# Banded attention on eight cores: the weighted sums over eight places of the TensorE array, and the next q projection ahead of them

**Trace summary.** One profiled execution on the slowest core, in us unless ns is written; L12 is line 12 of the kernel. 1 busy time (PEld: TensorE's weight loads), 2 busy tenths in 40 slices (PEclk: granted clock), 3 DMA queues, 4 the chain that ended last, 5 costly groups with the idle time before them and its releaser, 6 DMA issues.

```text
span 371.3 us, 11063 instructions; the slowest of 8 cores (369.2 to 371.3 us)
## 1 busy us (share of the span) xinstructions
PE 311.0 (84%) x4370; PEld 265.6 (72%) x4370; DVE 275.7 (74%) x522; ACT 202.7 (55%) x425; POOL 144.1 (39%) x111
## 2 busy tenths in 40 slices
PE   0086635137979999999999999999999999999997
PEld 0074434125967778988889888898888988889886
DVE  0097668599777898877686876868768687788895
ACT  0099999698437556365362643626346173460660
POOL 1010010010013997827447283562936639253011
PEclk9999975556798999999999999999999999999999
DMA  7999999999980310404133040441404314061006
GB/s 188 324 342 362 342 332 346 316 331 333 333 264 19 101 58 2 104 14 116 45 72 98 20 116 25 93 90 28 115 4 114 77 42 114 3 171 56 7 4 171
DMA packets 23075, 52.82 MB, mean 142 GB/s; under 512 B 1136, under 2 KB 18288, under 8 KB 22256
## 3 DMA queue, kind: packets, MB, share of 16 engines
q1 hardware_dynamic: 23024, 52.12, 46.8%
HBM read 43.72 MB, written 8.39 MB: 140 GB/s over the span
## 4 chain that ended last, share of the span: by engine, by line
PE 64%; DMA 16%; issue 8%; DVE 5%; SPq 3%; ACT 3%; DVEq 0%; ACTq 0%
PE ring L436 44%; DMA stat_ring<-in_x_rest 11%; PE ps_y L436 11%; PE ps_o L436 8%; DMA unit_mine<-in_unit 5%; SPq L387 3%; PE ring L453 1%; ACT x_raw L752 1%; ACT w_lo L768 1%; DVE prob L1208 1%; DVE v_sb L1169 1%; DVE total L1204 1%; DVE probT L1215 0%; DVE peak L1133 0%; DVE score L1128 0%
## 5 line engine op out<-in xcount | busy, mean ns | idle before, releaser
L436 PE MATMUL ring<-xT,w_hi 128*128 128x512 f32 x384 | 122.5, 403 | 0.2 <-DVE v_sb L1169 0.2
L436 PEld LDWEIGHTS ring<-xT,w_hi 128*128 128x128 f32 x384 | 70.1, 189 | 20.9 <-issue 4.8
L1025 DVE BATCH_NORM_STATS2 lane_stat<-stat_ring 128x6 f32<-128x256 f32 (+1 forms) x214 | 60.1, 365 | 33.0 <-DMA stat_ring<-in_x_own 20.3
L436 PE MATMUL ring<-xT,w_lo 128*128 128x512 f32 x192 | 75.0, 397 | 0.0
L956 POOL TENSOR_TENSOR xT<-x_centred,xT 128x1024 fp32r<-128x1024 f32 x15 | 35.9, 2396 | 79.7 <-ACT xT L793 79.1
L848 ACT ACTIVATE oT<-ps_o 128x1024 fp32r<-128x1024 f32 x14 | 14.4, 1028 | 81.3 <-PE ps_o L436 81.3
L952 POOL TENSOR_SCALAR x_centred<-x_raw,neg_mean 128x512 f32<-128x512 f32 x30 | 54.7, 1830 | 5.6 <-DVE xT L1099 5.6
L819 ACT ACTIVATE q_apart<-ring,bq 64x512 f32<-64x512 f32 x62 | 42.1, 681 | 2.1 <-PE ring L436 1.4
L453 PE MATMUL ring<-unit_mine,stat_ring 128*128 128x128 f32 x128 | 20.9, 301 | 25.9 <-DMA unit_mine<-in_unit 18.8
L436 PE MATMUL ps_y<-wo_hi,oT 128*128 128x256 f32 x224 | 42.6, 282 | 0.0
L436 PEld LDWEIGHTS ring<-xT,w_lo 128*128 128x128 f32 x192 | 36.1, 188 | 8.8 <-issue 0.3
(11 more groups left out here) (123 smaller groups left out, 449.7 us busy)
## 6 DMA issues: line engine op xcount, KB each, us to landing
stat_ring<-in_x_rest SPq DMA_DIRECT2D x3, 4096.0 KB, 24.3
stat_ring<-in_x_own SPq DMA_DIRECT2D x2, 4096.0 KB, 22.6
x_raw<-in_x_own SPq DMA_DIRECT2D x16, 512.0 KB, 6.3
out<-x_raw SPq DMA_DIRECT2D x13, 512.0 KB
stat_ring<-in_x_rest SPq DMA_DIRECT2D x3, 2048.0 KB, 22.2
stat_ring<-in_x_rest SPq DMA_DIRECT2D x12, 512.0 KB, 22.5
out<-x_raw SPq DMA_DIRECT2D x5, 256.0 KB
w_in<-in_w_in_t SPq DMA_DIRECT2D x1, 512.0 KB, 13.7
```

Of the source, the lines that this page charges most:

```text
L436: return pe.matmul(o, l, r, start=start, stop=stop)
L1025: last = dve.bn_stats(lane_stat[:, u, g].rearrange("p e s -> p (e s)"), slot(piece)[:, :, first:first + GS])
```

**Starting point.**

| | us |
|---|---|
| time, median of 3 runs | 372.63 (372.24 to 372.85) |
| span of the profiled execution, slowest core | 371.3 |
| TensorE (PE) busy | 311.0 (84%) |
| VectorE (DVE) busy | 275.7 (74%) |
| ScalarE (ACT) busy | 202.7 (55%) |
| GpSimd (POOL) busy | 144.1 (39%) |

**Task.**

```python
def _L0_conv_ref(x, w_in, b_in, w_out, b_out, band):     # band = 16
    B, T, F, C = x.shape
    H = NUM_HEADS                                        # 4
    D = C // H
    x2 = x.reshape(B * T, F, C)
    qkv = x2 @ w_in.T + b_in
    q, k, v = jnp.split(qkv, 3, axis=-1)
    ...
    scores = jnp.einsum('bhid,bhjd->bhij', q, k) / jnp.sqrt(jnp.asarray(D, x.dtype))
    keep = jnp.abs(i - j) <= band
    scores = jnp.where(keep, scores, -jnp.inf)
    attn = jax.nn.softmax(scores, axis=-1)
    out = jnp.einsum('bhij,bhjd->bhid', attn, v)
    out = out.transpose(0, 2, 1, 3).reshape(B * T, F, C)
    y = out @ w_out.T + b_out
    return y.reshape(B, T, F, C)

x = x + _L0_conv_ref(_gn(x), ...)                        # _gn: 32 groups, statistics over rows, tokens and the group's channels
```

**Change tried.** Only the main loop's sums change their places; the last two pairs keep four. A pair's second row uses, for each head, the other column half, so that heads and rows together cover eight places. The outputs lie in four banks: `ps_o` and the two banks of `ps_y`. Each row is now a ring of its own: its x gets its own margin of 16 tokens, k is projected unshifted and `k_sb` gets cleared margins. The second row's heads come out with their halves exchanged, so it is projected with a copy of the output weights whose partition halves are exchanged. `weigh_rows` waits until the output projection of the pair before has been taken out of `ps_y`. TensorE's order becomes scores of t, q of t+1, sums of t-1, k of t+1. The orders of the main loops of ScalarE and VectorE are as they were.

```diff
-        xT = sb("xT", [P, 2, 2, KH, HALO + RING + LINE], F32R)
+        xT = sb("xT", [P, 2, 2, KH, TOGETHER, HALO + SEQ], F32R)
...
-        k_sb = sb("k_sb", [P, KH, RING])
+        k_sb = sb("k_sb", [P, KH, HALO + RING + HALO])
...
-        ps_o = psum("ps_o", [P, KH, RING])
-        ps_y = psum("ps_y", [P, TOGETHER, RING])
+
+        ps_oy = psum("ps_oy", [P, KH + TOGETHER, RING])
+        ps_o, ps_y = ps_oy[:, 0:KH], ps_oy[:, KH:KH + TOGETHER]
...
+        def o_by_rows(t):
+
+            if t == LAST - 1:
+                return ps_o, heads_out(t)[:, 0], heads_out(t)[:, 1]
+            hi, lo = (oT[:, part].rearrange("p k (s q) -> p s k q", s=TOGETHER) for part in range(2))
+            return ps_oy[:, :, 0:SEQ].rearrange("p (s k) q -> p s k q", s=TOGETHER), hi, lo
...
+            def turn_over_w_out():
+
+                sp.wait_ge(wo_high_made, 1)
+                sp.wait_ge(wo_split, 1)
+                for src, dst in ((wo_hi, wo_hi_other), (wo_lo, wo_lo_other)):
+                    sp.dma_start(dst[0:D].bitcast(F32), src[D:2 * D].bitcast(F32)).then_inc(wo_other_in, 16)
+                    sp.dma_start(dst[D:2 * D].bitcast(F32), src[0:D].bitcast(F32)).then_inc(wo_other_in, 16)
...
             def weigh_pair(t):
-                for n in PAIR_BLOCKS:
...
-                    for h in range(HEADS):
-                        c, k = h % 2, h // 2
-                        lanes = slice(QB * h, QB * (h + 1))
-                        last = mm(window(ps_o[D * c:D * (c + 1), k], (QB * (n - 1)) % RING, 2 * QB),
-                                  v_sb[lanes, t % 2, n],
-                                  window(probT[lanes, t % 2], (KB * n - QB) % (KB * NB), 2 * QB),
-                                  start=n == PAIR_BLOCKS[0], stop=n == PAIR_BLOCKS[-1])
...
+            ROW_KEYS = (*range(0, HB, 2), *range(1, HB, 2))
+
+            def weigh(o, t, s, m, h, c, opens=True, closes=True):
+
+
+                lanes = slice(QB * h, QB * (h + 1))
+                probs = probT[lanes, t % 2, HB * KB * s:HB * KB * (s + 1)]
+                return mm(window(o[D * c:D * (c + 1)], (QB * (m - 1)) % SEQ, 2 * QB),
+                          v_sb[lanes, t % 2, HB * s + m], window(probs, (KB * m - QB) % (HB * KB), KB),
+                          start=opens and m == ROW_KEYS[0], stop=closes and m == ROW_KEYS[-1])
+
+            def weigh_rows(t):
+
+                pe.wait_ge(p_turned, TOGETHER * (t + 1))
+                if t >= 1:
+
+                    pe.wait_ge(y_kept, TOGETHER * t)
+                for m in ROW_KEYS:
+                    for s in range(TOGETHER):
+                        for h in range(HEADS):
+                            last = weigh(ps_oy[:, KH * s + h // 2, 0:SEQ], t, s, m, h, (h + s) % 2)
+                last.then_inc(o_done, 1)
...
                 scores(t)
+                project_q(t + 1)
                 if t >= 1:
-                    weigh_pair(t - 1)
-                project_q(t + 1)
+                    weigh_rows(t - 1)
                 project_k(t + 1)
...
-                act.activation(heads_out(t)[:, 0], ps_o[:], ACT.Identity).then_inc(ohi_made, 1)
+                weighed, high, _ = o_by_rows(t)
+                act.activation(high, weighed, ACT.Identity).then_inc(ohi_made, 1)
```

More of the change, by code:

```diff
@@ L68, in banded_attention @@
     HALO = BAND
-    LINE = 16
+    TOKENS, KEYS = slice(HALO, HALO + SEQ), slice(0, SEQ)
     GS = C // GROUPS
@@ L199, in banded_attention @@
         x_centred = sb("x_centred", [P, KH, RING])
+        wo_hi_other = sb("wo_hi_other", [P, KH, C], F32R)
+        wo_lo_other = sb("wo_lo_other", [P, KH, C], F32R)
         ring = psum("ring", [P, 2 * KH, RING])
-        ps_o = psum("ps_o", [P, KH, RING])
-        ps_y = psum("ps_y", [P, TOGETHER, RING])
+        ps_oy = psum("ps_oy", [P, KH + TOGETHER, RING])
+        ps_o, ps_y = ps_oy[:, 0:KH], ps_oy[:, KH:KH + TOGETHER]
         ps_bias = ps_y[:, 0, 0:C]
@@ L248, in banded_attention @@
         wo_split = sem("wo_split")
+        wo_other_in = sem("wo_other_in")
         bq_made = sem("bq_made")
@@ L267, in banded_attention @@
         v_turned = sem("v_turned")
+        margins_cleared = sem("margins_cleared")
         apart_cleared = sem("apart_cleared")
@@ L310, in last_weighed @@
             return (ring[:, QV], ps_o)[s][:, :, 0:SEQ]
+        def o_by_rows(t):
[3 more added lines that the diff above has]
+            return ps_oy[:, :, 0:SEQ].rearrange("p (s k) q -> p s k q", s=TOGETHER), hi, lo
         def heads_out(t):
-            return xT[:, 0, :, :, HALO:HALO + RING] if t == LAST - 1 else oT[:]
+            spare = xT[:, 0].rearrange("p h k s c -> p h k (s c)")
+            return spare[:, :, :, 0:RING] if t == LAST - 1 else oT[:]
         def projected(t, u, n):
@@ L407, in store @@
                 sp.dma_start(out_pairs[:, t], residual_of(t)).then_inc(y_out, 16)
+            def turn_over_w_out():
[4 more added lines that the diff above has]
+                    sp.dma_start(dst[D:2 * D].bitcast(F32), src[0:D].bitcast(F32)).then_inc(wo_other_in, 16)
             for t in range(LAST):
                 load_residual(t)
+                if t == 1:
+                    turn_over_w_out()
                 if t == LAST - 1:
@@ L533, in three, with by_rows @@
                 return mm(o, l_lo, r_hi, start=False, stop=k == KH - 1)
+            def by_rows(ap):
+                return ap.rearrange("p (s c) -> p s c", s=TOGETHER)
             def turned_product(t, bank, m, tokens):
@@ L538, in turned_product @@
                 for k in range(KH):
-                    last = three(ring[:, bank], w_hi[:, k, cols], w_lo[:, k, cols],
-                                 xT[:, h, 0, k, tokens], xT[:, h, 1, k, tokens], k)
+                    last = three(by_rows(ring[:, bank]), w_hi[:, k, cols], w_lo[:, k, cols],
+                                 xT[:, h, 0, k, :, tokens], xT[:, h, 1, k, :, tokens], k)
                 return last
@@ L546, in part @@
                 def part(keys, w, h, start=False, done=None):
-                    tokens = slice(0, RING) if keys else slice(HALO, HALO + RING)
                     for k in range(KH):
@@ L554, in part @@
                             cols = slice(C * keys + P * m, C * keys + P * (m + 1))
-                            last = mm(ring[:, KH * keys + m], w[:, k, cols], xT[:, 0, h, k, tokens],
+                            last = mm(by_rows(ring[:, KH * keys + m]), w[:, k, cols], xT[:, 0, h, k, :, TOKENS],
                                       start=start and k == 0, stop=done is not None and k == KH - 1)
@@ L561, in project_first @@
                 pe.wait_ge(w_high_made[1], KH)
-                pe.wait_ge(first_wrapped[0], 1)
                 part(1, w_hi, 0, start=True)
@@ L569, in project_first @@
                 part(0, w_hi, 1, done=q_done)
-                pe.wait_ge(first_wrapped[1], 1)
                 part(1, w_hi, 1, done=k_done)
@@ L578, in project_q @@
                 for m in tiles:
-                    turned_product(t, QV.start + m, m, slice(HALO, HALO + RING)).then_inc(q_done, 1)
+                    turned_product(t, QV.start + m, m, TOKENS).then_inc(q_done, 1)
             def project_k(t, tiles=range(KH)):
@@ L587, in project_k @@
                 for m in tiles:
-                    turned_product(t, KS.start + m, KH + m, slice(0, RING)).then_inc(k_done, 1)
+                    turned_product(t, KS.start + m, KH + m, TOKENS).then_inc(k_done, 1)
             def project_v(t, tiles=range(KH)):
@@ L592, in project_v @@
                     pe.wait_ge(w_made, 3)
+                    for h in range(2):
+                        pe.wait_ge(first_wrapped[h], 1)
                 if t >= 2:
@@ L601, in project_v @@
                         pe.wait_ge(q_kept, m + 1)
-                    last = turned_product(t, QV.start + m, 2 * KH + m, slice(0, RING))
+                    last = turned_product(t, QV.start + m, 2 * KH + m, KEYS)
                 if tiles[-1] == KH - 1:
@@ L618, in scores @@
                 pe.wait_ge(k_kept, KH * (t + 1))
+                if t == 0:
+                    pe.wait_ge(margins_cleared, 1)
                 if t == LAST:
@@ L621, in scores @@
                 for n in range(NB):
+                    first = KB * (n % HB)
                     for m in range(KH):
[L623 to L626, removed]
+                        last = mm(ring[2 * QB * m:2 * QB * (m + 1), KS.start + n // HB, first:first + KB],
+                                  q_apart[:, m, n].rearrange("p e i -> p (e i)"),
+                                  k_sb[:, m, QB * n:QB * n + KB])
@@ L627, in scores @@
                 last.then_inc(s_done, 1)
-            PAIR_BLOCKS = [*range(2, HB, 2), *range(3, HB - 1, 2), *range(HB, NB, 2), 0, 1, *range(HB - 1, NB, 2)]
+            ROW_KEYS = (*range(0, HB, 2), *range(1, HB, 2))
[5 more added lines that the diff above has]
+                          start=opens and m == ROW_KEYS[0], stop=closes and m == ROW_KEYS[-1])
@@ L634, in weigh_pair @@
```

(61 more changed lines are left out.)

**After the run.** Run time went up by 11.1%.

The changed kernel takes 414.94 us, the median of four runs; the kernel before took 372.74 us beside it. The ratio is taken over the runs of 413.06 to 415.29 us, without the fourth, 436.40 us, in which the cores of one die were slower at a lower clock: 1.1107, interval 1.1065 to 1.1149. The forecast direction was right, but 391.5 us and the range of 385 to 404 us were too low.

The account below looks back on a forecast made before the run. TensorE's own work was taken to bound the loop, with a second chain through ScalarE almost as long. A slip of 12 x 1.5 = 18 us plus about 1 us gave 391.5 us, range 385 to 404.

Parts of the forecast that it names:

- the late sums delay their copy: Main loop, ScalarE: exponentials and q copies start 1.5 us later, so the next pair's v projection slips by 1.5 us.
- The step that failed: the clock: v projection's wait in pairs 2 to 13: 12 x 1.5 = 18 us of slip, with no term for the clock.
- The term that was over-sized: eight places: Sums on TensorE: from 2.03 us to about 1.0 us, so 1.0 us less work in each of 14 sums.
- the first and last pairs together: Pair 1 and the last pairs: about 1 us added to the 18 us of pairs 2 to 13.
- the case of eight places that bring nothing: Sums on eight places no faster than on four: slip of 2.5 us and time about 403 us.

**Why the prediction was half right.**

**The main cause.** The kernel became 42 us slower because the sums were put behind the next q projection while ScalarE still copies the sums before it does the exponentials and the q copies; TensorE then waits for q before each v projection. The kernel before with only this order on TensorE, and four places, took 416.2 us against 372.1; the changed kernel with the q copies moved ahead of the sums' copy on ScalarE, and nothing else, took 376.0. The forecast had said that the late sums delay their copy, the copy delays the exponentials and the q copies, and these delay v. This step held: it put the wait at the right place and gave 1.5 us a pair; at full clock a pair took 17.46 us in place of 15.67, which is 1.79 us, some 21 us over 12 pairs.

**The step that failed: the clock.** The forecast priced the wait as lost time only and put nothing for the clock, which had been full in the loop of the kernel before. But in many pairs the granted clock fell to the lower of its two levels, 1.2 GHz, behind a wait of 2.05 us: TensorE had been idle and resumed, and soon after it was at the lower level (0.60 on average from 332.0 to 335.5 us, with the restart at 332.37). Such a pair took 19.0 us, 1.55 more. On the slowest core seven pairs show it, about 11 us. With eight throw-away matmuls in the wait the kernel with the order alone took 408.1 us in place of 416.2, and the clock in those stretches was 1.00. The Trainium skill, "TensorE: Matmul & The Clock Gate", section "HAM oscillation — how this bites in real kernels", describes such a loop, whose wait returns TensorE to the low clock in every pass and whose price is then paid each time; here the traces agree in kind, but only in some of the passes (with the order alone, pairs of 19.56 and 18.01 us alternate).

**The term that was over-sized: eight places.** The rate was expected to follow the places, so that the sums would go from 2.03 us to about 1.0. They took 1.52 us from their start to the next matmul, so the saving is 0.51 us. In the kernel before, scores on two places and sums on four had run at the same rate per place (62.8 and 63.4 ns for one matmul on one place); eight places did not carry this on. With the late sums the saving shortens the chain through ScalarE by that much: a full-clock pair took 18.01 us with four places and 17.46 with eight. The Trainium skill, "TensorEngine Tiling (Array Packing)", section "Theoretical Speedup", gives the factors of tiling as "up to"; the measured factor from four to eight places is 2.03 / 1.52 = 1.34.

**What was not foreseen: gaps for instructions.** In some pairs the sums or the projection behind them stop, mostly for 0.6 to 2.5 us, with no semaphore that the profile shows. Where a gap falls inside the sums it delays their copy in full: three pairs on the slowest core took 20.8 us, 3.4 over the full-clock pair, of which the gap is about 1.5 and the lower clock 1.55. With the places alone and the old order the kernel took 378.1 us against 372.1, with 7.0 to 9.1 us of such waits on each core. There the pairs without a gap took 15.64 us, as before, since v waits for q and the shorter sums gain nothing; the gaps, and the lower clock behind the two longest on the slowest core, come on top. On the slowest core of the changed kernel each gap around the sums ends 2.35 to 2.46 us after the start of a 16 KB load of instructions. The Trainium skill, "Runtime: NRT & Kernel Launch", section "Instruction fetch mechanics", says that instructions are fetched in 16 KiB blocks of 256; the trace agrees with the block (35 loads, 0.57 MB). The Trainium skill says there too that the fetch is hidden since dispatch is slower than the refill; the gaps read as an exception, where the sums go through 256 instructions in 1.4 us while data fill the DMA engines. Running the changed sums four places at a time did not remove the gaps (417.1 us, one of 2.54 us), and one of 2.21 us stands in the sums of the kernel with the old places and banks, the new order and the throw-away matmuls, so neither eight places nor four banks are needed for them. That they come of loads queued behind data is the reading that fits; no run took the data away, so this cause stays argued.

**The sum.** On the slowest core the first sums' copy came 143.19 - 139.93 = 3.3 us later (a q projection now stands before it, and this one ran mostly at the lower clock behind a wait of 1.87 us); the forecast had put about 1 us for the first and last pairs together. The 14 steps from there to the first copy of the last pair took 260.5 us against 221.2. Of these 39.3 us about 21.5 are the wait at full clock, 11 the low clock, 5 the gaps inside the sums; the remaining 2 were not assigned. The forecast had put the case of eight places that bring nothing at about 403 us, at full clock; the order alone, which is that case, took 416.2. The low clock and the gaps together are what carried the time out of the range.

**What to carry to other kernels.**

When a stage is moved on the bottleneck engine, follow what the other engines, whose order is fixed, do with its result: work queued behind the copy of that result is delayed too, and here it closed a loop back to TensorE. Where a new wait appears on TensorE, price it twice, once as time and once as the slower matmuls behind it; here a wait of 2.05 us cost up to 1.55 us more that way. A burst of very short matmuls spends instructions faster than anything else in the kernel, so its saving has to be measured with the stage that follows it.

**What was unexpected in the hardware.**

- Behind 2.05 us of idle time TensorE's clock fell in some pairs and not in others, with the same wait in each: with the order alone the pairs alternate between 19.5 and 18.0 us on most cores. In the changed kernel it is partly luck: on core 4 (401.9 us, mean granted clock 0.945) it fell behind one wait of the loop, on core 1 (413.7 us, 0.913) behind seven. Pairs whose idle time was split in two (1.07 us behind the sums, 1.01 before v, core 1 of the changed kernel from 248.76 to 255.38 us) kept the full clock.
- From four to eight array places the 128 matmuls of the sums went from 2.03 to 1.52 us.
- TensorE stopped for up to 2.54 us with no semaphore that the profile shows, near the same instruction counts in different kernels, and went on about 2.4 us after a 16 KB instruction load began.
